# Reordering three engines inside a step of a pairwise-product network, and its top layers by single groups

**Profiler page.** One profiled execution on the slowest core, in us unless ns is written; L12 is line 12 of the kernel. 1 busy time (PEld: TensorE's weight loads), 2 busy tenths in 40 slices (PEclk: granted clock), 3 DMA queues, 4 the chain that ended last, 5 costly groups with the idle time before them and its releaser, 6 DMA issues.

```text
span 483.4 us, 6892 instructions
## 1 busy us (share of the span) xinstructions
PE 428.9 (89%) x2406; PEld 277.8 (57%) x2436; DVE 317.1 (66%) x522; ACT 229.5 (47%) x437; POOL 311.6 (64%) x324
## 2 busy tenths in 40 slices
PE   4278877999899999999999999999999999999997
PEld 1044444666466655666566655666566656666696
DVE  3376777677787775777777785677777784478400
ACT  1234555445545545455445445555445455354422
POOL 6777777777777777777777777777777777000000
PEclk9669999899999999999999999999999999999999
DMA  4221221200000000000000000000000000000000
GB/s 143 60 60 37 45 56 41 55 8 7 7 7 8 7 7 8 7 7 9 8 6 9 6 8 7 7 7 8 6 8 9 6 7 8 1 1 1 1 1 0
DMA packets 17644, 8.40 MB, mean 17 GB/s; under 512 B 6565, under 2 KB 16938, under 8 KB 17610
## 3 DMA queue, kind: packets, MB, share of 16 engines
q0 software_dynamic: 10240, 2.58, 6.3%
q1 hardware_dynamic: 7370, 5.39, 3.8%
HBM read 7.94 MB, written 0.00 MB: 16 GB/s over the span
## 4 chain that ended last, share of the span: by engine, by line
PE 66%; POOL 12%; issue 9%; DVE 6%; ACT 5%; DMA 1%; ACTq 0%; POOLq 0%
PE l_ps L392 15%; POOL emb L310 12%; PE x_ps L346 11%; PE prod_ps L376 9%; PE z_ps L324 6%; PE x_ps L341 6%; DVE low L673 3%; PE x_ps L343 3%; PE x_ps L342 3%; ACT high L535 3%; PE l_ps L413 3%; PE x_ps L353 3%; PE l_ps L418 2%; DVE rest L636 2%; ACT parts L509 2%
## 5 line engine op out<-in xcount | busy, mean ns | idle before, releaser
L310 POOL DMA_INDIRECT emb<-in_tables,rows_at x320 | 311.4, 973 | 99.8 <-issue 97.2
L658 DVE TENSOR_TENSOR products<-z_ps,first 128x512 f32<-128x512 f32 x224 | 149.7, 680 | 6.7 <-ACT first L521 3.4
L673 DVE TENSOR_TENSOR low<-products,high 128x512 fp32r<-128x512 f32 x128 | 89.2, 697 | 74.0 <-ACT high L535 71.2
L535 ACT CAST high<-products 128x512 fp32r<-128x512 f32 x128 | 79.5, 621 | 28.7 <-DVE products L658 28.7
L392 PEld LDWEIGHTS l_ps<-prod,w_sb 128*128 128x128 f32 x624 | 74.8, 192 | 14.8 <-issue 14.8
L341 PE MATMUL x_ps<-high,ws_h 128*128 128x512 f32 x128 | 62.3, 487 | 19.1 <-DVE low L673 18.6
L392 PE MATMUL l_ps<-prod,w_sb 128*128 128x128 f32 x624 | 79.1, 278 | 0.0
L346 PE MATMUL x_ps<-products,ws_a 128*128 128x512 f32 x128 | 71.2, 641 | 0.2
L556 ACT COPY prod<-prod_ps 128x640 f32<-128x640 f32 x64 | 44.4, 694 | 41.1 <-PE prod_ps L376 41.1
L324 PE MATMUL z_ps<-x,select 64*128 64x512 bf16 (+1 forms) x221 | 49.8, 396 | 12.6 <-DVE x L648 9.6
L376 PE MATMUL prod_ps<-xb,x1t 64*128 64x160 f32 x512 | 52.1, 322 | 1.8 <-ACT x1t L547 1.8
(11 more groups left out here) (56 smaller groups left out, 353.1 us busy)
## 6 DMA issues: line engine op xcount, KB each, us to landing
emb<-in_tables,rows_at POOLq DMA_INDIRECT x320, 2.3
w_sb<-in_w SPq DMA_DIRECT2D x3, 640.0 KB, 4.4
weights<-in_wt SPq DMA_DIRECT2D x2, 512.0 KB, 3.9
w_sb<-in_w SPq DMA_DIRECT2D x1, 576.0 KB, 4.6
select_f<-in_select SPq DMA_DIRECT2D x1, 512.0 KB, 3.3
ws_a<-in_w0a SPq DMA_DIRECT2D x1, 448.0 KB, 4.5
ws_b<-in_w0b SPq DMA_DIRECT2D x1, 448.0 KB, 5.7
idx<-in_ids SPq DMA_DIRECT2D x1, 140.0 KB, 5.6
```

The lines of the kernel that those rows point to most:

```text
L310: pool.indirect_dma_start(emb[0:rows, s % EMBS, j, :], None, tables, bass.IndirectOffsetOnAxis(ap=rows_at[0:rows, s, j:j + 1].bitcast(U32) ...
L535: nc.scalar.copy(high[:, i % len(SPLIT), :], products[:, n % RING, :]).then_inc(split_high, 1)
L658: nc.vector.tensor_tensor(products[:, n % RING, :].rearrange("p (b d) -> p b d", d=D), z_bank(c)[:, :].rearrange("p (d b) -> p b d", d=D), ...
L673: nc.vector.tensor_tensor(low[:, i % len(SPLIT), :], products[:, n % RING, :], high[:, i % len(SPLIT), :], ALU.subtract).then_inc(split_lo ...
```

**Starting point.**

| what | us |
| --- | --- |
| time, median of 3 runs (lowest, highest) | 484.31 (482.22, 486.1) |
| the profiled execution, its time | 485.16 |
| the profiled execution, its span | 483.4 |
| PE busy, whole span | 428.9 (89%) |
| DVE busy, whole span | 317.1 (66%) |
| ACT busy, whole span | 229.5 (47%) |
| POOL busy, whole span | 311.6 (64%) |
| PE waits from 120 to 400 us, for DVE's `low` / for DVE's turned parts | 10.0 / 7.5 |
| PE in the top layers (L409, L413, L418, L422): groups 0 to 5, in pairs of 256 columns | 36.6 |
| PE in the top layers: groups 6 and 7, singly, 128 columns | 15.0 |
| chain of waits: the stretch that it follows POOL's gathers | 3.0 to 80.2 |
| PE busy in the loop's end and after it: 420 to 456 / 456 to 484 | 34.07 / 24.68 |

**Reference program.**

```python
e = jnp.stack([tbl_0[ids[:, 0]], ..., tbl_38[ids[:, 38]]], axis=1)   # b, 39, 16
X0 = Xi = e
for W in (W0, W1):                       # (39*39, 128), (39*128, 128)
    z = jnp.einsum('bmd,bnd->bdmn', X0, Xi)
    z = z.reshape(z.shape[0], z.shape[1], M0 * Xi.shape[1])
    Xi = jnp.einsum('bdp,po->bod', z, W)
    res.append(Xi)
z = jnp.sum(jnp.concatenate(res, axis=1), axis=-1)          # b, 256
h = jnp.concatenate([z, dense_ctx], axis=1)                 # b, 272
h = jnp.maximum(h @ W_top1 + b_top1, 0.0)                   # 512
h = jnp.maximum(h @ W_top2 + b_top2, 0.0)                   # 256
y = h @ W_top3
```

**Patch.** Three things change. In ACT's list the roundings of products 0 to 3 stand ahead of the copies of layer 2, and the parts of the next step are made earlier; DVE takes `part_rest` before chunk 5 to match. In PE's list `turn_x` and the picks of the next step's first factors move up from ahead of `layer1(s, 5)` to ahead of `layer1(s, 3)`, and `fill(s, 2)` moves down. The top layers of groups 0 to 5 run one group at a time, seven blocks of 128 columns in each of the steps 8, 12, 16, 20, 24 and 28, instead of two groups together in seven blocks of 256 columns over steps 12 and 16, 20 and 24, and 28.

```diff
-TOPS = [((0, 1), {12: 4, 16: 3}), ((2, 3), {20: 4, 24: 3}), ((4, 5), {28: 7}), ((6,), {}), ((7,), {})]
-TOP_FILLS = {4: (0, 1, 3, 5), 3: (0, 1, 3), 7: range(7)}
+TOPS = [((g,), {GROUP * (g + 2): 7}) for g in range(GROUPS - 2)] + [((6,), {}), ((7,), {})]
+TOP_FILLS = {7: range(7)}
...
-            return l2_ps[:, 2 * GB:4 * GB] if TOPS[u][1] else z_ps[(MLP * u + i) % 2][:, 0:GB]
+            return l2_ps[:, 2 * GB:3 * GB] if TOPS[u][1] else z_ps[(MLP * u + i) % 2][:, 0:GB]
...  PE
                 fill(s, 1)
-                fill(s, 2)
                 if s:
                     multiply_layers(s - 1, 0)
                 wait_made(s, 2)
                 pick(s, 5)
                 pick(s, 6)
+                fill(s, 2)
                 layer1(s, 0)
...
                 layer1(s, 2)
-                fill(s, 5)
-                layer1(s, 3)
                 turn_x(s)
-                layer1(s, 4)
-                fill(s, 6)
                 if s + 1 < STEPS:
                     wait_made(s, 5)
                     pick_first(s + 1)
                     pick(s + 1, 0)
                     pick(s + 1, 1)
+                fill(s, 5)
+                layer1(s, 3)
+                layer1(s, 4)
+                fill(s, 6)
                 layer1(s, 5)
...  ACT
             round_high(0, 0)
+            round_high(0, 1)
             for s in range(STEPS):
                 end_fill(s, 0)
+                round_high(s, 2)
                 if s:
                     copy_x1t(s - 1)
-                round_high(s, 1)
                 end_fill(s, 1)
-                round_high(s, 2)
-                end_fill(s, 2)
+                round_high(s, 3)
+                if s + 1 < STEPS:
+                    part_high(s + 1)
                 if s:
                     copy_prod(s - 1, 0)
-                round_high(s, 3)
+                end_fill(s, 2)
+                round_high(s, 4)
                 end_fill(s, 3)
+                if s + 1 < STEPS:
+                    part_mid(s + 1)
                 if s:
                     copy_prod(s - 1, 1)
-                round_high(s, 4)
+                end_fill(s, 4)
                 if s + 1 < STEPS:
-                    part_high(s + 1)
-                    part_mid(s + 1)
-                end_fill(s, 4)
+                    copy_first(s + 1)
                 end_fill(s, 5)
                 end_fill(s, 6)
                 if s + 1 < STEPS:
-                    copy_first(s + 1)
                     round_high(s + 1, 0)
+                    round_high(s + 1, 1)
                 copy_x1(s)
...  DVE
-                    if c == CHUNKS - 1 and s + 1 < STEPS:
+                    if c == 5 and s + 1 < STEPS:
+                        part_rest(s + 1)
+                    if c == 6 and s + 1 < STEPS:
                         part_low(s + 1)
                         turn_parts(s + 1)
                     multiply_fields(s, c)
-                    if c == CHUNKS - 2 and s + 1 < STEPS:
-                        part_rest(s + 1)
```

More of the change, by code:

```diff
@@ L484, in _ @@
             end = STEPS - 1
-            top_layers(3, 0)
+            top_layers(6, 0)
             turn_x1(end)
-            top_layers(3, 1)
+            top_layers(6, 1)
             multiply_layers(end, 0)
-            top_layers(3, 2)
+            top_layers(6, 2)
             multiply_layers(end, 1)
-            top_layers(3, 3)
+            top_layers(6, 3)
             layer2(GROUPS - 1, 0, 13)
-            top_layers(3, 4)
+            top_layers(6, 4)
             layer2(GROUPS - 1, 13, 26)
-            top_layers(3, 5)
+            top_layers(6, 5)
             layer2(GROUPS - 1, 26, NF)
-            top_layers(3, 6)
+            top_layers(6, 6)
             for i in range(MLP):
-                top_layers(4, i)
+                top_layers(7, i)
         @block.scalar
@@ L561, in copy_outs @@
                 at = slice(g % 2 * GB, (g % 2 + 1) * GB)
-                if g in (2, 4, 6):
-                    act.wait_ge(mlp_done, MLP * (g // 2 - 1) + MLP1)
+                if g >= 2:
+                    act.wait_ge(mlp_done, MLP * (g - 2) + MLP1)
                 nc.scalar.copy(outs[:, 0, at], prod[:, g % 2, NF, :])
@@ L614, in _ @@
                 if s + 1 < STEPS:
-                    copy_first(s + 1)
                     round_high(s + 1, 0)
+                    round_high(s + 1, 1)
                 copy_x1(s)
             end = STEPS - 1
-            end_top(3, 0)
+            end_top(6, 0)
             copy_x1t(end)
-            end_top(3, 1)
+            end_top(6, 1)
             copy_prod(end, 0)
-            end_top(3, 2)
+            end_top(6, 2)
             copy_prod(end, 1)
             for i in range(3, MLP - 1):
-                end_top(3, i)
+                end_top(6, i)
             copy_outs(GROUPS - 1)
-            end_top(3, MLP - 1)
+            end_top(6, MLP - 1)
             for i in range(MLP):
-                end_top(4, i)
+                end_top(7, i)
         @block.vector
```

**Predicted.** PE was taken to set the pace from about 83 us to the loop's end at 456 us, the gathers up to 80 us. 484 - 20 (waits) + 8 (single groups) = 472 us; forecast 473 us, between 465 and 482 us.

**Outcome.** Faster: a run takes 1.3% less time than it did.

The kernel after takes 478.05 us (median of 4 runs, 477.6 to 479.24) against 484.82 us before (4 runs in all, 482.22 to 486.1): a ratio of 0.9871, 95% interval 0.9825 to 0.9916, so 6.8 us less. Its profiled execution took 477.6 us, with a span of 475.5 us (483.4 before). PE was busy for 436.7 us, DVE 318.8, ACT 233.6, POOL 325.1.

A forecast was written before the change was run, and what follows sets the result against it.

The forecast's parts named there:

- The main cause of the gain: From about 83 to 456 us PE loses time only to late DVE, idling 1.76 us for ACT's rounding behind layer 2's copy.
- the two waits: PE's waits for `low` and turned parts, about 0.5 and 0.4 us a step, should nearly vanish: 18 of some 22 us.
- The other side: If DVE doesn't get ahead, moved-up picks make PE wait 1.5 us a step: 506 us; slower by over 1%: 0.10.
- the gathers leave room: Gathers with their gaps take 409 us in all, then some 14 us of a step and 28 us of the end follow.
- the single groups: Top layers on PE: 7.5 us a group singly against 6.1 us in pairs, so six groups add 8.4 us.
- The sum: Whole kernel: 484 - 20 + 8 = 472 us.
- -20 us of waits: PE's waits won: 18 us from 110 us to the loop's end, and 2 us more before that.

**Why the prediction was right, and where it was too hopeful.**

**The main cause of the gain was named rightly.** The prediction said that PE sets the pace and loses time to DVE's late results, and that DVE is late because it idles for ACT's roundings, which stood behind copies of layer 2. DVE's idle time in front of `low` fell from 74.0 to 20.3 us. PE's waits for `low` went from 18.6 us to none. Its waits for the turned parts went from 9.6 us to none at the picks that the prediction counted; at the other picks they went from 7.1 to 13.5 us, 12.4 of it in the first two steps. ACT's order (with DVE's to match) is what did it: the kernel before with this part alone took 477.8 us, as fast as with all three; the kernel after without it took 558.49 us, because PE, with the picks of the next step moved up, waited 2.3 us for the turned parts in most steps, 73.9 us in all. In size, the two waits that the prediction put at some 22 us from 110 us to the loop's end come to 20.5 us there (11.7 and 8.8); it took 18 us of them as won.

**The other side was named rightly, but priced too low.** The prediction put the case that DVE doesn't get ahead at 506 us, by 1.5 us of waiting a step. In the kernel after with the old order put back on ACT and DVE it is 558.49 us: the wait was 2.3 us in most steps, and behind some of the waits PE's granted clock fell to the lower level (0.51 over 3.5 us behind one of them), which no term of that sum held. PE was busy for 465.1 us there, against 428.9 us before the change.

**The step that failed is "the gathers leave room".** The prediction took 409 us for the gathers from the profile before (311.4 us busy and 97.2 us between them), as if that didn't depend on the change. After it they took 422.1 us (324.9 and 97.2), and the last one ended at 425.2 us instead of 411.7 us. A step of ten gathers now lasts some 13.2 us (422.1 us over 32), where the steps of PE without top layers last 12.1 us when nothing holds them. So the gathers set the pace through the first steps, up to about 136 us, and twice they made PE wait for 1.3 us; behind one of these waits its granted clock was 0.52 for 7 us, behind the other 0.58 for 4.1 us. The prediction let the gathers bind only up to 80 us. Two runs show that this is the missing part: with nine gathers a step instead of ten from step 6 on the kernel took 466.93 us, and with all ten gathers, but DVE's remainders on half the columns, 467.42 us, both some 11 us under 478.05.

**Why the gathers became longer.** A gather that starts while DVE is in the middle of a subtraction with both operands in SBUF is held up until about 0.1 us before that subtraction's end. In the kernel after, by the timeline:

```profile
188.00 0.69 DVE L671 TENSOR_TENSOR small<-products,small 32x512 fp32r<-32x512 f32 x1
188.25 1.26 POOL L310 DMA_INDIRECT emb<-in_tables,rows_at  x1 [0.30 <-issue]
```

In the kernel before:

```profile
234.72 0.68 DVE L658 TENSOR_TENSOR products<-z_ps,first 128x512 f32<-128x512 f32 x1
234.74 0.94 POOL L310 DMA_INDIRECT emb<-in_tables,rows_at  x1 [0.30 <-issue]
...
237.24 0.94 POOL L310 DMA_INDIRECT emb<-in_tables,rows_at  x1 [0.30 <-issue]
237.81 0.69 DVE L673 TENSOR_TENSOR low<-products,high 128x512 fp32r<-128x512 f32 x1 [2.41 <-ACT high L535]
```

The first gather took 1.26 us, 0.32 us over the usual 0.94, having started 0.44 us before the end of such an instruction; one that starts in a multiplication, whose one operand is in PSUM, or that is already under way when `low` starts, isn't longer. Counted over the whole timeline, 113 of the 320 gathers before started inside a DVE subtraction of two SBUF operands, with a mean of 1.017 us against 0.948 us of the rest; after it 127 did, with 1.116 us against 0.947 us. Over 0.94 us these are 8.6 us before and 22.3 us after, and the difference, 13.7 us, is about what the gathers grew by (13.5 us). The number of such starts rose little; what changed is where in the subtraction they fall. Before, 22 of the 113 started within 0.05 us of its start and took the usual 0.94 us, and only 31 took over 1.00 us; after it, 97 of the 127 did. Taking these subtractions on half the columns brought the mean gather from 1015 to 965 ns. The Trainium skill, page "SBUF — State Buffer", section "Who interferes with whom", says that a DVE instruction with two SBUF inputs contends with a GpSimd instruction that reads SBUF. The Trainium skill, same page, section "Summary: rules for kernel authors", says that of two such instructions the second to issue is blocked until the first has finished. The 1.26 us agrees with both; the 0.69 us of the `low` that started inside a gather doesn't agree with the second, since it was not held up.

**The top layers were sized too high.** The prediction added 8.4 us for the single groups, from busy time: 7.5 us a group against 6.1 us. The kernel after with pairs again took 479.44 us, so that there the cost wasn't seen at all; with pairs ACT still waited 47.6 us for gathers. With nine gathers a step, pairs gave back 3.1 us (463.83 against 466.93 us), and eight undisturbed steps differed by 1.9 us, which is 5.6 us for six groups. The busy sums count the time in which matmuls overlap more than once: four on 128 columns, which at a mean of 307 ns count 1.2 us, stand in the kernel after in 0.71 us:

```profile
293.55 0.71 PE L413 MATMUL l_ps<-outs,weights 128*128 128x128 f32 x4
```

**The sum.** Foreseen were -20 us of waits and +8 us of top layers, 472 us by the sum. Without the gathers' limit the same kernel comes to 467 us, and with the top layers in pairs as well to 463.83 us, 21 us under the 484.82 us before: the waits were sized about right, and the single groups cost some 3 to 6 us in place of 8. The gathers take back 11 us, and 478 us is left. That the forecast of 473 us came within 5 us is in part luck, since a term that was too high stood against a missing one that weighed more.

Open: which of ACT's moves counts most (the roundings, or the parts made earlier) wasn't separated, nor was what the moved picks add once ACT's order is there and the gathers don't bind.

**What to carry to other kernels.**

When a step is made shorter, compare its new length with the next engine's whole step, its gaps included: here 12.1 us on PE against 12.8 us of gathers, which looked like spare time as long as PE took 13.1 us and more. Don't take the other engine's duration over from the old trace if the change moves instructions that share something with it. And read a wait for a copy through to its own wait: PE's new wait for ACT's `prod` (13.8 us with ACT's and DVE's new order alone) came from ACT's wait for a gather in front of it in its list (in the case read, ACT stood 2.29 us for the gather and PE then 0.93 us for ACT).

**What the runs showed of the hardware.**

- A gather from POOL that started during a DVE subtraction of two SBUF operands was held up until about 0.1 us before its end (0.32 us longer with 0.44 us of the subtraction left). In the kernel after, this holds for all 102 gathers that started with more than 0.15 us left and not at once with the subtraction: they were longer by what was left less 0.10 to 0.17 us. A DVE subtraction that started during a gather kept its 0.69 us.
- One wait of PE of 1.3 us in an otherwise full stretch was followed by 7 us at a granted clock of 0.52; late gathers and the lower clock cost those four steps 4.4 us. Not every wait of that length was followed by the lower level: behind one of 1.32 us in the kernel before, which ended at 71.6 us, the granted clock was 1.00 up to 84 us.
- In this profile the busy times of short matmuls can't be added up: four that stood in 0.71 us count 1.2 us.
